# Reordering the int8 block's column maxima, weight maxima and ternary-feed products in the first stages of a four-layer kernel

### Which function is being tuned?

```python
def _smooth_quant_linear(x, w):
    amax_x = jnp.max(jnp.abs(x), axis=0)
    amax_w = jnp.max(jnp.abs(w), axis=0)
    s = jnp.sqrt(jnp.maximum(amax_x, EPS) / jnp.maximum(amax_w, EPS))
    s = jnp.maximum(s, EPS)
    xs = x / s
    ws = w * s
    x_scale = jnp.maximum(jnp.max(jnp.abs(xs), axis=-1, keepdims=True), EPS) / QMAX
    w_scale = jnp.maximum(jnp.max(jnp.abs(ws), axis=-1, keepdims=True), EPS) / QMAX
    x_q = jnp.clip(jnp.round(xs / x_scale), -QMAX, QMAX)
    w_q = jnp.clip(jnp.round(ws / w_scale), -QMAX, QMAX)
    return x_q @ w_q.T * x_scale * w_scale.T
def _expert_forward(xe, guw, dw):
    h = _smooth_quant_linear(xe, guw)
    gate, up = jnp.split(h, 2, axis=-1)
    return _smooth_quant_linear(jax.nn.silu(gate) * up, dw)
...
    h = jnp.einsum('bsd,hd->bsh', x, ternarize_weight(w_fc))
    h = jnp.square(jax.nn.relu(h))
    return jnp.einsum('bsh,dh->bsd', h, ternarize_weight(w_proj))
...
x = x + jnp.tanh(g_xattn[0]) * _L0_xattn_ref(_layernorm(x, axis=-1), fside_BxS2xS2_0, ctx_1024)
x = x + jnp.tanh(g_ffn[0]) * _L0_ffn_ref(_layernorm(x, axis=-1), L0_ffn_w_fc, L0_ffn_w_proj)
x = x + jnp.tanh(g_xattn[1]) * _L1_xattn_ref(_layernorm(x, axis=-1), ctx_1024, mask_BxS2_bf1, ...)
x = x + jnp.tanh(g_ffn[1]) * _L1_ffn_ref(_layernorm(x, axis=-1), ...)
```

### What was edited?

Only the order of instructions changes; no operation is added or removed.

- TensorE and GpSimd: the down layer's column maxima are turned after slot 5 (before: after slot 4), and GpSimd smooths the down weight after the squares' low part of slot 6 (before: ahead of it).
- VectorE: the second half of the gate/up weight's column maxima goes behind the gated product; the down weight's row maxima and scales go ahead of the scaling of x; two of the four low parts of the turned normed x go ahead of smoothing x.
- TensorE: behind the down product, `hidden(b-1, 9)` goes ahead of `turn_colmax(b+1, 0)`, and `project(b-1, 7)` behind it.

```diff
@@ POOL, iteration
             slot(5)
             if first_c:
                 split_q(0)
+            slot(6)
             if main:
                 smoothed(b, 1)
-            slot(6)
@@ DVE
             ch.link(V.tensor_tensor(half[:, :, :], wa[:, 0:2, :], wa[:, 2:4, :], ALU.max))
+
+        def head_colmax_w_last():
             V.tensor_tensor(cmax[:, 0:D], half[:, 0, :], half[:, 1, :], ALU.max).then_inc(s_cm, 1)
@@ DVE, smooth_x
             wait_alone(dve, s_rows, 2 * b + k + 1, s_passed)
+            if turned is not None:
+                turned_lo(turned, (0, 1))
             ch.link(V.tensor_tensor(x_, x_, inv_row.broadcast_to([P, TT, width]), ALU.mult))
             if turned is not None:
-                turned_lo(turned)
+                turned_lo(turned, (2, 3))
@@ DVE
-        def turned_lo(b):
-
-            for t in range(DT):
+        def turned_lo(b, chunks=range(DT)):
+
+            for t in chunks:
@@ DVE, iteration
                 gated_product(ch, b)
+                if ahead:
+                    head_colmax_w_last()
                 smooth_ratio(ch, b, 1)
...
                 smooth_x(ch, b, 1, hh[:, :, 0:DC])
+                scale_w(ch, b, 1)
                 quantize_x(ch, b, 1, hh[:, :, 0:DC])
-                scale_w(ch, b, 1)
                 integers_x(1, hh[:, :, 0:DC])
@@ PE, iteration
             slot(4)
+            slot(5)
             if main:
                 turn_colmax(b, 1)
-            slot(5)
             slot(6)
@@ PE, iteration
             if main:
                 product(b, 1)
             if feed:
-                project(b - 1, HT - 3)
+                hidden(b - 1, HT - 1)
             if ahead:
                 turn_colmax(b + 1, 0)
             if feed:
-                hidden(b - 1, HT - 1)
+                project(b - 1, HT - 3)
                 project(b - 1, HT - 2)
                 project(b - 1, HT - 1)
```

### What does the profiler show before the change?

How to read it: one execution, slowest core, us unless ns; L and a number is a source line. 1 busy time by engine, 2 the same in 40 slices (tenths; PEclk the granted TensorE clock), 3 DMA queues, 4 the chain that set the end, 5 groups by cost and what they waited for, 6 DMA issues and landing times. The chain is left out here.

```text
span 1633.6 us, 23798 instructions
## 1 busy us (share of the span) xinstructions
PE 1428.0 (87%) x7114; PEld 1144.0 (70%) x7115; DVE 1025.8 (63%) x2190; ACT 771.0 (47%) x1452; POOL 563.3 (34%) x590
## 2 busy tenths in 40 slices
PE   1468787887999999999987999999999997299996
PEld 1246565566788888888866788888888875178885
DVE  6886867554666666666666666666666678973332
ACT  2445454454554545545453554554545544264442
POOL 1143424324323333332331323423333322145554
PEclk8579898999999999999998999999999999699999
DMA  4201000010000000001001100000100005736555
GB/s 181 103 26 39 26 13 0 1 62 33 21 13 19 32 13 32 19 30 44 19 13 51 53 14 19 32 13 20 32 13 32 0 26 193 258 78 117 107 110 77
DMA packets 56302, 81.08 MB, mean 50 GB/s; under 512 B 3440, under 2 KB 32624, under 8 KB 56256
## 3 DMA queue, kind: packets, MB, share of 16 engines
q1 hardware_dynamic: 47520, 60.07, 10.8%
q0 software_dynamic: 8736, 20.45, 7.0%
HBM read 61.90 MB, written 18.61 MB: 49 GB/s over the span
## 5 line engine op out<-in xcount | busy, mean ns | idle before, releaser
L686 POOL TENSOR_SCALAR probs<-probs,row_sum_inv 128x512 f32<-128x512 f32 x256 | 176.7, 697 | 461.1 <-DVE row_sum_inv L1481 461.1
L1001 ACT ACTIVATE probsT_hi<-ps 128x512 fp32r<-128x512 f32 x256 | 150.9, 590 | 242.2 <-PE ps L1987 242.1
L974 ACT ACTIVATE probs<-masked_scores,neg_max 128x512 f32<-128x512 f32 x256 | 184.8, 722 | 31.0 <-DVE neg_max L1462 29.7
L1462 DVE CUSTOM_DVE_ANT_0 masked_scores<-ps,penalty 128x512 f32<-128x512 f32 x256 | 174.8, 684 | 31.5 <-DVE x_tok L1537 14.8
L1493 DVE TENSOR_TENSOR probsT_lo<-ps,probsT_hi 128x512 fp32r<-128x512 f32 x256 | 176.6, 690 | 28.4 <-ACT probsT_hi L1001 25.0
L1987 PE MATMUL ps<-ident,probs 128*128 128x128 f32 x1024 | 153.9, 273 | 2.9 <-DVE probsT_lo L1493 2.0
L1987 PEld LDWEIGHTS ps<-ident,probs 128*128 128x128 f32 x1024 | 128.4, 142 | 37.2 <-DVE probsT_lo L1493 2.8
L1537 DVE SCALAR_TENSOR_TENSOR x_tok<-ps,y_gate,x_tok 128x512 f32<-128x512 f32 x128 | 96.0, 751 | 61.9 <-PE ps L1828 60.2
L1520 DVE TENSOR_TENSOR oT_lo<-ps,oT_hi 128x512 fp32r<-128x512 f32 x64 | 44.3, 692 | 133.5 <-ACT oT_hi L1013 133.5
L1826 PE MATMUL ps<-kT_hi,qT_hi 128*128 128x512 f32 x256 | 109.9, 429 | 6.9 <-DVE neg_max L1462 3.9
L1826 PE MATMUL ps<-xT_hi,wq_hi 128*128 128x512 f32 x256 | 111.3, 435 | 0.4 <-PE ps L1849 0.4
(11 more groups left out here) (339 smaller groups left out, 3391.4 us busy)
## 6 DMA issues: line engine op xcount, KB each, us to landing
wq_raw<-in_L_xattn_Wq SPq DMA_DIRECT2D x16, 512.0 KB, 3.3
wo_raw<-in_L_xattn_Wo SPq DMA_DIRECT2D x16, 512.0 KB, 3.3
x_tok<-in_x SPq DMA_DIRECT2D x4, 1024.0 KB, 6.3
gate_up<-in_fside_BxS2xS SPq DMA_DIRECT2D x4, 1024.0 KB, 6.1
out_y<-x_tok SPq DMA_DIRECT2D x4, 1024.0 KB, 9.3
normed_rows<-d_x_normed SPq DMA_DIRECT2D x4, 1024.0 KB, 8.1
expert_raw<-in_L_ffn_gate_w SPq DMA_DIRECT2D x8, 512.0 KB, 8.8
expert_raw<-in_L_ffn_up_w SPq DMA_DIRECT2D x8, 512.0 KB, 9.4
```

The source lines that it names most:

```text
L686: ins = G.tensor_scalar(pr[h][:, i, :], pr[h][:, i, :], rinv[h][:, i:i + 1], 1.0, ALU.mult, ALU.mult)
L974: A.activation(pr[h][:, i, :], sm[i][:, :], ACT.Exp, bias=nbias[h][:, i:i + 1], scale=-1.0, accum_out=rsum[h][:, i:i + 1]).then_inc(s_exp[ ...
L1001: A.activation(pTh[:, i, :], ps[:, 2 + i % 2, :], ACT.Copy).then_inc(s_pth, 1)
L1462: V.tensor_tensor_reduce(out=sm[i][:, :], in0=ps[:, i % 2, :], in1=pen[:, bl, :], scale=-SCALE, scalar=3.0e38, op0=ALU.add, op1=ALU.min, a ...
```

### How long did it take before?

| | before |
|---|---|
| median of 3 runs | 1636.24 us (1631.03 to 1636.88) |
| the profiled execution | 1635.4 us, span 1633.6 us |
| granted TensorE clock, mean | 0.951 |
| PE busy | 1428.0 us (87%) |
| DVE busy | 1025.8 us (63%) |
| ACT busy | 771.0 us (47%) |
| POOL busy | 563.3 us (34%) |

### Faster or slower?

The edit saved 0.88% of the run time.

The kernel after takes 1621.10 us (1619.13 to 1623.02), against 1636.24 us before, each the median of five executions; the ratio is 0.9912, 95% interval 0.9893 to 0.9930. The profiled execution's span is 1619.3 us, 14.3 us shorter than before, at nearly the same mean granted clock (0.953 against 0.951).

The account below looks back on a forecast made before the run. TensorE, the busiest engine, was taken to stop at waits for serial steps: 5.5 us in each of three iterations (16.5 us), about 1 us in iteration 0, minus 4 us for reappearing waits, gives 13.5 us less, 1622.7 us, range 1614 to 1632.

Parts of the forecast that it names:

- the ledger: Prediction's sum of TensorE waits removed: 5.5 us in each of three iterations, about 1 us in the first.
- the edits ahead of the down product: Later turn, earlier low part and earlier weight scales: 2.11 + 1.72 + 1.0 = 4.8 us an iteration at the down product.
- wait for the down layer's column maxima: First half of an iteration: the 2.11 us wait goes, as TensorE has a slot's products while VectorE reduces.
- wait for the squares' low part of slot 6: First half of an iteration: the 1.72 us wait goes, the low part no longer standing behind the 2.40 us smoothing.
- the weight scales: Before the down product: row maxima no longer behind the 2.96 us scaling of x; 1 us an iteration counted.
- edits behind the down product: Second half of an iteration: waits at the turn of the normed x shrink; 0.7 us counted in each of three iterations.
- the split of the low parts: Two low parts ahead of smoothing x remove most of a 2.77 us wait; 0.7 us an iteration counted.
- The last fc product moved up: Second half: the 1.74 us wait for the last low part goes, but mostly off the path, behind ScalarE's normed x.
- The half of the gate/up maxima put last: VectorE's second half of the gate/up column maxima, behind the gated product: given no gain.
- Iteration 0: First iteration: about 1 us gained, added to the sum for the three later ones.
- The allowance: 4 us taken off the summed gain for waits that reappear.
- The strongest objection: ScalarE's slot 5 ReLU behind the smoothing root delays projections; 5 us or more an iteration back, about 1637 us; slower 0.04.

### Why the time came out near the forecast although the split of the gain did not

**The main cause.** The change took 15.1 us off (1636.24 to 1621.10 us) because TensorE, the busiest engine, waited less in the first stages. Between 55 us and the last add of the ternary block its idle time fell from 88.0 to 73.8 us, 14.2 us, while its busy time fell by 2.4 us. The forecast was 13.5 us less, ending at 1622.7 us. The direction held, and so did the general mechanism, fewer waits of TensorE; the ledger, which gave each edit its own price, did not. That the sum came out is in good part luck: the edits ahead of the down product were priced at 4.8 us in each of three iterations, 14.4 us, and took 7.3 us off by themselves, while those behind it were priced at 0.7 us in each, 2.1 us, and took 8.5 us off. The two errors cancel.

**The waits at the column maxima and at the low part.** The forecast was that TensorE's wait for the down layer's column maxima (2.11 us an iteration) goes, since they are turned a slot later, and that its wait for the squares' low part of slot 6 (1.72 us) goes too, since GpSimd makes it ahead of smoothing the weight. In iteration 1 the first is absent, the second 0.69 us. With only these two edits the idle time fell by 8.7 us and the time by 6.6 us, where the ledger had 11.5. And they are not what the change lives on. Without them, but with the weight scales moved and all edits behind the down product, the kernel took 1622.39 us, so that leaving them out costs about 1.3 us, which the measurement cannot tell from none, and not 11.5. This is the step that failed: a wait removed on TensorE was booked as time won, though TensorE next waits for the same VectorE and GpSimd chain, a slot or two later.

**The weight scales.** The ledger gave the down weight's row maxima and scales, moved ahead of the scaling of x, 1 us an iteration on top of the others. Alone they were worth 11.2 us; on top of the other two 0.7 us; and the change without them took 1617.88 us, so that nothing shows that the whole change needs them. In iteration 1 the wait for the rounded weight fell from 3.00 to 1.62 us, but the wait for the scaled x, now second, rose from 0.48 to 2.25 us: 3.48 us became 3.87. GpSimd's scaling of the weight, four 128x256 operations, took 2.64 us in place of 2.09, as it now runs beside VectorE's scaling of x. So the edits ahead of the down product are largely alternatives. Either way the stretch from the gate/up to the down product shrinks from 35.8 to between 31.5 and 31.8 us in iteration 1: 31.6 with the scales alone, 31.5 with turn and low part alone, 31.8 with these three edits or with the whole change. The parts differ, though: the scales alone cut TensorE's idle time there by 1.4 us (7.32 to 5.89) and its busy time by 2.8, the turn and low part its idle time by 2.4 us and its busy time by 1.9. In the first case most of it is a higher granted clock (1.00 against 0.92).

**What holds the down product then.** With the whole change, turn and low part bring the spread rows early, but VectorE starts smoothing x only at 146.72, 3.1 us after the rows were spread (143.63), because it is still normalizing the next batch. Those four operations took 1.92 us before, and 3.95 after, beside GpSimd's low parts and the start of its smoothing:

```profile
142.59 3.95 DVE L1180 TENSOR_SCALAR a_x_normed<-x_tok,a_mean_var,a_rstd 128x512 f32 x4
142.91 1.36 POOL L643 TENSOR_TENSOR relu_sq_lo<-relu_sq,relu_sq_hi 128x512 fp32r<-128x512 f32 x1 [4.38 <-ACT relu_sq_hi L878]
144.97 1.29 POOL L643 TENSOR_TENSOR relu_sq_lo<-relu_sq,relu_sq_hi 128x512 fp32r<-128x512 f32 x1 [0.70 <-ACT relu_sq_hi L878]
```

In the kernel before, the same kind of collision sat further on in the same chain: the scale of x, 128x4, took 1.48 us and ended at 155.23 with GpSimd's smoothing (152.81 + 2.40 = 155.21), and the scaling of x took 2.96 us, where it took 1.14 with only turn and low part moved:

```profile
153.75 1.48 DVE L1237 TENSOR_SCALAR x_scale<-rowmax 128x4 f32<-128x4 f32 x1
155.14 1.28 POOL L643 TENSOR_TENSOR relu_sq_lo<-relu_sq,relu_sq_hi 128x512 fp32r<-128x512 f32 x1
156.99 1.29 POOL L643 TENSOR_TENSOR relu_sq_lo<-relu_sq,relu_sq_hi 128x512 fp32r<-128x512 f32 x1 [0.56 <-ACT relu_sq_hi L878]
```

So in iterations 1 and 2 about 3 us of collision went out of the scale and the scaling of x; 2.0 us came back at the normalization of the next batch, and 0.6 us at the weight's scale (0.74 us in place of 0.17). Counted from the gate/up product of iteration 1, smoothing x starts 1.0 us earlier than before (18.07 us against 19.06), and the down product follows it 3.0 us sooner (13.71 us against 16.72). Iteration 3 shows the other case. It has no next batch to normalize, VectorE starts smoothing x as soon as the rows are there, and the collision stayed at the scale of x:

```profile
292.71 2.35 DVE L1241 TENSOR_SCALAR x_scale<-rowmax 128x4 f32<-128x4 f32 x1
292.64 2.40 POOL L623 TENSOR_TENSOR w_smoothed<-down,smooth_row 128x1024 f32<-128x1024 f32 x1
```

There the stretch from the gate/up to the down product shrank by 2.3 us (33.89 to 31.60), in iterations 1 and 2 by 4.0. No run took the collision away by itself, so its share is read from the traces and not shown by a run. The forecast took all durations as fixed. The Trainium skill, "SBUF — State Buffer", section "Who interferes with whom", says that `tensor_scalar` can run in a mode which takes the port pair that VectorE shares with GpSimd, that whoever issues first holds the pair for the whole instruction, and that the other fully blocks. The trace agrees where GpSimd came first: a 128x4 operation that takes 0.17 us elsewhere ended 0.02 us after GpSimd's, in iteration 1 of the kernel before and in iteration 3 of the kernel after. The same section says that `tensor_reduce` never contends on this chip; the row maxima took 1.22 us beside the smoothing, as they do without it.

**The edits behind the down product.** The ledger gave them 0.7 us in each of three iterations, though iteration 3 has no next batch to smooth, so that the split of the low parts does nothing there. They were worth 8.5 us alone, and without them the kernel took 1628.59 us, 7.5 us more than with them. Three terms were missed. The split of the turned low parts (two of the four ahead of smoothing the next batch's x) acts in iteration 0 too, where the wait for them was 6.42 us and became 3.94: alone it took 4.5 us off. The last fc product moved up was called mostly off the path, and its wait of 1.74 us was to go; that wait was still 1.09 us, and alone it took 2.3 us off, which the measurement cannot tell from none, while all waits for the squares' low parts fell by 1.3 us. The half of the gate/up maxima put last was given nothing; alone it took 1.7 us off, also inside its interval, and the waits for the column maxima fell by 1.2 us. The three add up to the 8.5 us that they have together, which with two terms inside their intervals may be chance.

**Iteration 0.** It was given about 1 us; the lead at the first product of iteration 1 was 3.5 us. The shorter wait for the low parts (6.42 to 3.94 us) is in it, but no single edit shows that lead: with the split alone the idle time from the down product of iteration 0 to the gate/up product of iteration 1 fell by 2.2 us, its busy time rose by 2.1 us at a lower clock (0.77 against 0.84), and the lead was 0.2 us. With all edits behind the down product and none ahead of it, it was 1.5 us; with the three edits ahead of it alone, that product came 1.5 us later than before.

**The allowance.** 4 us were taken off for waits that come back. The lead reached 17.9 us at 336 us, against a forecast sum of 17.5 before that allowance, and ended at 14.3 us in the profiled executions. 1.5 us of it went in the 60 us behind that point, where TensorE's clock was 0.89 and not 0.97 and the same 224 matmuls kept it busy 3.1 us longer. The last 2.1 us went behind that, where TensorE was busy 2.9 us longer (1164.4 against 1161.5 us) and idle 0.8 us less. So what came back was busy time of TensorE and not waits: the size of the allowance was about right, its reason was not.

**The strongest objection** was that ScalarE's ReLU of slot 5 now stands behind the root of the smoothing ratio, and that projections would be late in every slot. The ReLU did start right behind the root, at 140.74, but the projection that needs it waited only 0.69 us, and all waits for the squares' low parts in the first stages fell from 10.6 to 6.4 us.

**What stays open.** The six edits change TensorE's busy time as well, from 6.8 us less to 2.2 us more for the same work, through where the low-clock stretches fall. In iteration 1 of the kernel before, 128x512 matmuls took 0.63 us in place of 0.39 from 141.7 to 144.7 us, behind a wait of 2.11 us; with only the weight scales moved they took 0.39 us behind a wait of 2.15 us at the same place, though in that iteration the edit acts only later. What places these stretches was not tested, and for edits of this size it can decide as much as the waits do.

### What carries over to other kernels?

Waits on the busiest engine that hang on one chain of other engines are not to be added up: ask for each whether the next wait on the same chain has slack behind it, and expect two edits that shorten the way to the same product to be alternatives. Here the scales alone cut the idle time by 5.6 us, turn and low part by 8.7, and all three by 9.4. A total that comes out does not show that its terms are right: leave edits out one at a time, and look at idle and busy time apart. Durations on VectorE and GpSimd are not fixed once one's work moves beside the other's: look for small operations that take many times their usual time. And price an edit in the first iteration as well, where the same wait can be the longest.

### What did the runs show of the hardware?

A VectorE `tensor_scalar` on 128x4 took 1.48 us, not 0.17, when it started 0.94 us behind a GpSimd operation of 2.40 us, and 2.35 us when it started 0.07 us behind one; each time both ended within 0.02 us of each other. Four 128x256 ones took 2.96 us beside two GpSimd operations, in place of 1.14. GpSimd lost time too, but less: two low parts took 1.36 and 1.29 us beside VectorE's normalization, in place of 1.28, and its four 128x256 `tensor_scalar` 2.64 us in place of 2.09 beside the scaling and rounding of x.

The granted clock differed between kernels that do the same TensorE work in another order. From the gate/up to the down product of iteration 1 it was 0.92 in the kernel before, 1.00 with only the weight scales moved and 0.90 with the turn and the low part moved as well; TensorE was busy 28.46, 25.69 and 27.35 us there. These are its two levels, 1.2 and 2.4 GHz, mixed in one mean.
